# The first stage of a two-layer kernel reordered: image loads, squared sums, score weights and plane parts

**Profiler page.** How to read it: one execution, slowest core, us unless ns; L and a number is a source line. 1 busy time by engine, 2 the same in 40 slices (tenths; PEclk the granted TensorE clock), 3 DMA queues, 4 the chain that set the end, 5 groups by cost and what they waited for, 6 DMA issues and landing times.

```text
span 1876.6 us, 29918 instructions
## 1 busy us (share of the span) xinstructions
PE 1649.6 (88%) x11143; PEld 1018.5 (54%) x11143; DVE 1484.6 (79%) x2631; ACT 1033.4 (55%) x1544; POOL 596.7 (32%) x676
## 2 busy tenths in 40 slices
PE   7776878899889989389999999999999999999683
PEld 7751222699789989144444544445444454444342
DVE  5779999537766679889987998879988788884873
ACT  4379000133636155367777766677766776677620
POOL 2335878300256025424760130002280004000633
PEclk9897999999899999599999999999999999999897
DMA  6660363000000024000120021000132012000892
GB/s 159 252 163 23 93 151 87 8 1 1 1 1 2 1 72 116 3 1 1 23 57 1 13 34 34 12 1 23 24 80 57 1 57 62 7 12 19 296 377 104
DMA packets 132429, 114.03 MB, mean 61 GB/s; under 512 B 40384, under 2 KB 109376, under 8 KB 131744
## 3 DMA queue, kind: packets, MB, share of 16 engines
q1 hardware_dynamic: 128352, 108.00, 20.2%
q0 software_dynamic: 1536, 3.08, 0.5%
q10 hardware_dynamic: 2400, 1.03, 0.3%
HBM read 83.99 MB, written 21.88 MB: 56 GB/s over the span
## 4 chain that ended last, share of the span: by engine, by line
PE 67%; DVE 17%; issue 7%; ACT 6%; DMA 2%; POOL 1%; SPq 0%; POOLq 0%; DVEq 0%; ACTq 0%
PE PS L561 5%; PE PS L563 5%; PE PS L562 5%; PE PS L582 5%; PE PS L583 5%; PE PS L584 5%; PE PS L1467 5%; PE PS L1540 4%; PE PS L1549 4%; PE PS L543 4%; DVE U L1251 4%; PE PS L1700 3%; ACT Z L829 2%; DVE U L1308 2%; PE PS L531 2%
## 5 line engine op out<-in xcount | busy, mean ns | idle before, releaser
L826 ACT ACTIVATE Z<-PS,MI 128x1024 f32<-128x1024 f32 (+2 forms) x288 | 300.3, 1043 | 250.7 <-PE PS L563 221.3
L1033 DVE TENSOR_TENSOR DB<-Z 128x1024 f16<-128x1024 f32 (+2 forms) x288 | 333.4, 1158 | 100.9 <-ACT Z L829 51.7
L1013 DVE TENSOR_REDUCE MI<-PS 128x1 f32<-128x512 f32 (+2 forms) x576 | 356.8, 640 | 36.8 <-PE PS L543 20.2
L829 ACT ACTIVATE Z<-PS,MI 128x1024 f16<-128x1024 f32 (+2 forms) x288 | 298.5, 1037 | 0.0
L739 POOL TENSOR_SCALAR U<-U,Z 128x128 f32<-128x128 f32 x128 | 71.8, 576 | 323.0 <-DVE MI L1063 323.0
L756 POOL TENSOR_SCALAR Z<-U,Z 128x128 f32<-128x128 f32 x104 | 66.6, 652 | 338.9 <-PE PS L584 236.4
L1263 POOL TENSOR_TENSOR U<-A,U 128x1408 f32<-128x1408 f32 x45 | 142.3, 3209 | 42.6 <-PE PS L1672 22.1
L1251 DVE TENSOR_TENSOR U<-A,PS 128x1408 f32<-128x1408 f32 x99 | 152.9, 1616 | 3.3 <-PE PS L1666 3.2
L1672 PE MATMUL PS<-U 128*32 128x352 f32 x1152 | 112.7, 495 | 0.1
L582 PE MATMUL PS<-Z,A 128*128 128x512 f16 (+3 forms) x288 | 104.3, 362 | 6.2 <-ACT CST L837 6.2
L582 PE MATMUL PS<-Z,V 128*128 128x512 f16 (+3 forms) x288 | 104.0, 361 | 4.0 <-ACT CST L837 4.0
(11 more groups left out here) (437 smaller groups left out, 3595.1 us busy)
## 6 DMA issues: line engine op xcount, KB each, us to landing
V<-in_L_ffn_weight SPq DMA_DIRECT2D x16, 1024.0 KB, 11.4
U<-in_L_ffn_weight SPq DMA_DIRECT2D x14, 1024.0 KB, 14.6
A<-x_planes SPq DMA_DIRECT2D x24, 528.0 KB, 9.4
U<-in_x SPq DMA_DIRECT2D x16, 512.0 KB, 4.3
V<-in_x SPq DMA_DIRECT2D x4, 2048.0 KB, 14.0
Z<-in_x SPq DMA_DIRECT2D x16, 512.0 KB, 4.7
out<-U SPq DMA_DIRECT2D x16, 512.0 KB, 3.4
token_rows<-U SPq DMA_DIRECT2D x16, 512.0 KB, 3.9
```

What stands on the lines that cost most here:

```text
L826: act.activation(EX32[u % 2][:, 0:w], s, ACT.Exp, scale=SCALE / (QUP * KUP), bias=pb).then_inc(sem("ex_ev"), 1)
L829: act.activation(EHI[u % 3][:, 0:w], s, ACT.Exp, scale=SCALE / (QUP * KUP), bias=pb).then_inc(sem("hi_ev"), 1)
L1013: dve.tensor_reduce(bm[:, g % 2, t, k:k + 1], PS[:, 4 + chunk_no[c] % 2, 0:w], AX.X, ALU.max).then_inc(sem("ch_ev"), 1)
L1033: dve.tensor_tensor(ELO[u % 3][:, 0:w], EX32[u % 2][:, 0:w], EHI[u % 3][:, 0:w], ALU.subtract).then_inc(sem("lo_ev"), 1)
```

**Starting point.**

| what | value |
|---|---|
| time, median of 3 runs | 1873.72 us (1869.31 to 1873.76) |
| the profiled execution's own time | 1878.36 us |
| its span | 1876.6 us |
| TensorE busy | 1649.6 us (88%) |
| VectorE busy | 1484.6 us (79%) |
| ScalarE busy | 1033.4 us (55%) |
| GpSimd busy | 596.7 us (32%) |

**Task.**

```python
def _inorm(x, w, b):                       # per image, over H and W
    mu, var = mean(x), var(x)
    return (x - mu) * rsqrt(var + EPS) * w + b

def _fno_layer(x, conv_w, skip_w):         # spectral conv on a few modes + 1x1 skip
    ...                                    # rfft2 -> low modes * weights -> irfft2

def _L0_conv_ref(x, ...):                  # x: B=4, T=32, H=W=128
    xn = _inorm(x.reshape(B * T, 1, H, W), norm1_w, norm1_b)
    k, q, v = (_fno_layer(xn, cw, sw) for ... in "KQV")   # 32 heads each
    p_attn = softmax(q . k / sqrt(Hs * Ws))               # per batch and head, T x T
    p = _fno_layer(p_attn @ v, Pcw, Psw)
    a = _inorm(p + xa, attn_w, attn_b)
    ...                                    # two more spectral layers, m0 and m1
    return out

x = x + _L0_conv_ref(_gn(x), ...)          # _gn: zero mean, unit variance for each batch and
                                           # each 4 columns of W, over T, H and the 4 columns
t = tokens(x)
t = t + attention(layernorm(t)); t = t + expert_ffn(layernorm(t))
```

**Modification.** The constants' part `fh` and four image chunks are issued first, and the other constants after them; there are four chunk buffers in place of three. The squared sums are made for two chunks at a time by four matmuls in TensorE's four column groups (a sliding one-column constant PICK picks the row); the sums then lie in 32 rows with a column of the image for each element, so ScalarE copies them out, TensorE transposes them and VectorE rearranges them. The small broadcast parameters are issued on GpSimd's queue. The score weights CR and CI move from VectorE to GpSimd, and their transposes behind the second Fourier step. GpSimd makes the second and third bf16 part of the planes, and waits with them until A is scaled (`a_ready`). The load of the second copy of the images moves behind the loads of the modes, and its normalization into the first four value rounds.

```diff
-        XN = Uf[:, 0:3072].rearrange("p (c i w) -> p c i w", c=3, i=8)
-        XQ = Uf[:, 3072:5120].rearrange("p (c i w) -> p c i w", c=2, i=8)
+        XN = Uf[:, 0:4096].rearrange("p (c i w) -> p c i w", c=4, i=8)
+        XQ = Uf[:, 4096:8192].rearrange("p (c i w) -> p c i w", c=4, i=8)
+        SQ = Uf[:, 8192:8704]
+        PICK = Uf[:, 8704:8743]
...
         def plane_parts(pool):
 
-            pool.wait_ge(sem("consts_in"), 16)
             pool.wait_ge(sem("once_dve"), MADE["e"])
             for q in range(3):
                 p = P3[:, q, :]
                 pool.tensor_copy(EHZ[0:NH, q], p[:, 0:4 * MR].rearrange("p (r m) -> p r m", m=MR))
                 pool.tensor_copy(EHD[0:NH, q], p[:, 4 * MR:M].rearrange("p (r m) -> p r m", m=MR)).then_inc(sem("eh_pool"), 1)
+            pool.wait_ge(sem("consts_in"), 16 * 2)
             for j in range(3):
                 s = slice(NH * j, NH * j + NH)
                 pool.tensor_copy(SEL[s, :].rearrange("p (n t) -> p n t", t=T), ident[s, s].unsqueeze(2).broadcast_to([NH, NH, T]))
+            pool.wait_ge(sem("a_ready"), 1)
             for q in range(3):
                 pool.wait_ge(sem("eh_dve"), q + 1)
                 p = ER[:, q, :]
                 pool.tensor_copy(EHZ[NH:2 * NH, q], p[:, 0:4 * MR].rearrange("p (r m) -> p r m", m=MR))
                 pool.tensor_copy(EHD[NH:2 * NH, q], p[:, 4 * MR:M].rearrange("p (r m) -> p r m", m=MR)).then_inc(sem("eh_pool"), 1)
+            for q in range(3):
+                pool.wait_ge(sem("eh_pool"), 3 + q + 1)
+                for h, at in ((EHZ, slice(0, 4 * MR)), (EHD, slice(4 * MR, M))):
+                    ins = pool.tensor_tensor(h[2 * NH:3 * NH, q], ER[:, q, at].rearrange("p (r m) -> p r m", m=MR),
+                                             h[NH:2 * NH, q], ALU.subtract)
+            ins.then_inc(sem("once_pool"), 1)
+
+        def score_weights(pool, later):
+
+            ks, qs = headc[0:NH, 0:1], headc[0:NH, 1:2]
+            flat = V[0:NH, 4224:7488].rearrange("p (w m c) -> p w m c", w=3, c=2)
+            ar, ai, br, bi = flat[:, 0, :, 0], flat[:, 0, :, 1], flat[:, 1, :, 0], flat[:, 1, :, 1]
+            pool.wait_ge(sem("once_dve"), MADE["qkv"])
+            pool.tensor_tensor(T1, ai, bi, ALU.mult)
+            pool.tensor_scalar(CI, br, ks, None, ALU.add)
+            later(pool.tensor_scalar(CR, br, qs, None, ALU.mult))
+            pool.tensor_tensor(T2, ar, CI, ALU.mult)
+            pool.tensor_tensor(CI, CI, ai, ALU.mult)
+            later(pool.tensor_tensor(CR, CR, T1, ALU.add))
+            later(pool.tensor_tensor(CR, CR, T2, ALU.add))
+            later(pool.tensor_scalar(T1, ar, qs, None, ALU.add))
+            later(pool.tensor_tensor(T1, T1, bi, ALU.mult))
+            later(pool.tensor_tensor(CI, CI, T1, ALU.subtract))
+            for c in (CR, CI):
+                later(pool.tensor_scalar(c, c, 128.0, None, ALU.mult))
+                later(pool.tensor_scalar(c[:, 0:1], c[:, 0:1], 0.5, None, ALU.mult))
+                ins = pool.memset(c.rearrange("p (k x) -> p k x", x=LX)[:, 1:16, 0:1], 0.0)
+            ins.then_inc(sem("once_pool"), 1)
 
...
         @block.sync
         def _(sp):
-            sp.dma_start(CST[:], io["consts"]).then_inc(sem("consts_in"), 16)
-            for i in range(3):
+            sp.dma_start(fh_wide, io["consts"][:, fh_at:fh_at + 128]).then_inc(sem("xn_in0"), 16)
+            for i in range(4):
                 sp.dma_start(XN[:, i], x_nat[:, 8 * i:8 * i + 8, :]).then_inc(sem(f"xn_in{i}"), 16)
-            for c in range(3, 16):
-                sp.wait_ge(sem("f1_mm"), 2 * (c - 2))
-                sp.wait_ge(sem("xsq"), c - 2)
-                sp.dma_start(XN[:, c % 3], x_nat[:, 8 * c:8 * c + 8, :]).then_inc(sem(f"xn_in{c % 3}"), 16)
+            sp.dma_start(CST[:, 0:fh_at], io["consts"][:, 0:fh_at]).then_inc(sem("consts_in"), 16)
+            sp.dma_start(CST[:, fh_at + 128:], io["consts"][:, fh_at + 128:]).then_inc(sem("consts_in"), 16)
+            for c in range(4, 16):
+                sp.wait_ge(sem("f1_mm"), 2 * (c - 3))
+                sp.wait_ge(sem("xsq"), c - 3)
+                sp.dma_start(XN[:, c % 4], x_nat[:, 8 * c:8 * c + 8, :]).then_inc(sem(f"xn_in{c % 4}"), 16)
 
...
             sp.wait_ge(sem("e_out"), 48)
-            sp.wait_ge(sem("once_mm"), ONCE["ct"])
-            sp.wait_ge(sem("eh_dve"), 6)
-            for i in range(4):
-                sp.dma_start(V[:, 4096 * i:4096 * (i + 1)], x_img[:, 4096 * i:4096 * (i + 1)]).then_inc(sem("xi_in"), 16)
-
...
             for n in range(8):
                 load_modes(n // 4, n % 4)
+            sp.wait_ge(sem("once_mm"), ONCE["ct"])
+            sp.wait_ge(sem("once_pool"), BY_POOL_ONCE["eh"])
+            for i in range(4):
+                sp.dma_start(V[:, 4096 * i:4096 * (i + 1)], x_img[:, 4096 * i:4096 * (i + 1)]).then_inc(sem("xi_in"), 16)
...
             pool_steps = Steps(pool, sem("pool_step"))
+            for i, n in enumerate("KQPV"):
+                row = io[f"L0_conv_{n}sw"] if n == "P" else io[f"L0_conv_{n}sw"].rearrange("n a -> a n")
+                pool.dma_start(headw[:, i, :], row.broadcast_to([128, NH])).then_inc(sem("par_in"), 16)
+            for i, n in enumerate(PAR):
+                src = io[f"L0_conv_{n}"]
+                src = src if n.startswith("m") and n.endswith("sw") else src.unsqueeze(0)
+                pool.dma_start(PAR[n], src.broadcast_to([128, 1])).then_inc(sem("par_in"), 16)
+            score_weights(pool, pool_steps.later)
             plane_parts(pool)
+            pool.wait_ge(sem("once_pool"), BY_POOL_ONCE["eh"])
             pool.wait_ge(sem("xlt_ev"), 1)
             pool.wait_ge(sem("x_out"), 48)
...
             for c in range(16):
-                pe.wait_ge(sem(f"xn_in{c % 3}"), 16 * (c // 3 + 1))
+                pe.wait_ge(sem(f"xn_in{c % 4}"), 16 * (c // 4 + 1 + (c % 4 == 0)))
                 for q in range(2):
-                    half_forward(0, 2 * c + q, lambda j: XN[:, c % 3, 4 * q + j, :], "f1_ev")
-                pe.wait_ge(sem("xsq"), c + 1)
-                for j in range(8):
-                    mm = pe.matmul(PS[:, 4, 8 * c + j:8 * c + j + 128], XQ[:, c % 2, j, :], ones, start=True, stop=True)
-                mm.then_inc(sem("sq_mm"), 1)
-
-            pe.wait_ge(sem("once_dve"), MADE["c"])
-            for c, src in enumerate((CR, CI)):
-                for k in range(NLC):
-                    w = min(128, ML - 128 * k)
-                    mm = pe.transpose(PS[0:w, 5, 160 * c + 32 * k:160 * c + 32 * k + 32], src[:, 128 * k:128 * k + w], ident[0:NH, 0:NH])
+                    half_forward(0, 2 * c + q, lambda j: XN[:, c % 4, 4 * q + j, :], "f1_ev")
+                if c % 2:
+                    if c == 1:
+                        pe.wait_ge(sem("once_dve"), MADE["pick"])
+                    pe.wait_ge(sem("xsq"), c + 1)
+                    for j in range(4):
+                        i = c // 2
+                        mm = pe.matmul(PS[32 * j:32 * j + 32, 4, :], PICK[:, 7 - i:39 - i],
+                                       XQ[:, (c - 1 + j // 2) % 4, 4 * (j % 2):4 * (j % 2) + 4, :].rearrange("p i w -> p (i w)"),
+                                       start=i == 0, stop=i == 7)
+                    mm.then_inc(sem("sq_mm"), 1)
+
+            pe.wait_ge(sem("consts_in"), 16 * 2)
+            pe.wait_ge(sem("once_act"), BY_ACT_ONCE["sq"])
+            for n in range(4):
+                mm = pe.transpose(PS[:, 7, 128 * n:128 * n + 128], SQ[:, 128 * n:128 * n + 128], ident)
             mm.then_inc(sem("once_mm"), 1)
 
...
             forward(0, "f2_mm_x")
 
+            pe.wait_ge(sem("once_pool"), BY_POOL_ONCE["c"])
+            for c, src in enumerate((CR, CI)):
+                for k in range(NLC):
+                    w = min(128, ML - 128 * k)
+                    mm = pe.transpose(PS[0:w, 5, 160 * c + 32 * k:160 * c + 32 * k + 32], src[:, 128 * k:128 * k + w], ident[0:NH, 0:NH])
+            mm.then_inc(sem("once_mm"), 1)
...
-            for i, n in enumerate(PAR):
-                src = io[f"L0_conv_{n}"]
-                src = src if n.startswith("m") and n.endswith("sw") else src.unsqueeze(0)
-                act.dma_start(PAR[n], src.broadcast_to([128, 1])).then_inc(sem("w_in"), 16)
             for c in range(16):
-                act.wait_ge(sem(f"xn_in{c % 3}"), 16 * (c // 3 + 1))
-                if c >= 2:
-                    act.wait_ge(sem("sq_mm"), c - 1)
-                act.activation(XQ[:, c % 2], XN[:, c % 3], ACT.Square).then_inc(sem("xsq"), 1)
+                act.wait_ge(sem(f"xn_in{c % 4}"), 16 * (c // 4 + 1 + (c % 4 == 0)))
+                if c >= 4:
+                    act.wait_ge(sem("sq_mm"), (c - 4) // 2 + 1)
+                act.activation(XQ[:, c % 4], XN[:, c % 4], ACT.Square).then_inc(sem("xsq"), 1)
                 for k in range(2 * c, 2 * c + 2):
                     act.wait_ge(sem("f1_mm"), k + 1)
```

(77 more changed lines are left out.)

**After the run.** The kernel now needs 0.71% less time.

The changed kernel took 1859.9 us (median of 4 runs, 1858.24 to 1861.14) beside 1873.74 us for the kernel before (4 runs): a ratio of 0.9929, 95% interval 0.9909 to 0.9949, or 13.8 us saved. The span of the profiled execution is 1859.2 us.

The account below looks back on a forecast made before the run. The prediction took TensorE to bound the first stage until 72.2 us. With 25 to 26 us saved there and about 2 us added on the path, it summed to about 22 us saved: 1852 us, range 1844 to 1862.

Parts of the forecast that it names:

- both chains: First stage: TensorE's chunks bind until 72.2 us; VectorE's weight work, until 70.0 us, must also be out of the way.
- TensorE's and ScalarE's prices: First stage: 512-column squares about 0.9 us, TensorE about 2.25 us a chunk; ScalarE bounds at 2.32, about 2.45 with waits.
- The first chunk "near 7 us": Image load: no longer behind the constants, the first chunk should land near 7 us instead of 12.8.
- The stage's end "near 46 to 47 us": First stage: sixteen chunks in some 39 us, ending near 46 to 47 us instead of 72.2; 25 to 26 us saved.
- VectorE free at "44 to 48 us": VectorE's weight work: about 41 us after an earlier start and moved work, 44 to 48 with waits for GpSimd's casts.
- "About 2 us added" on the path: After the chunks: ScalarE's copy of the squared sums, four transposes and one more step add about 2 us.
- room elsewhere: Low parts, second image copy and normalization in the value rounds lie on engines that have room there.
- The forecast's way to be slower, the value stage: Value rounds: image load ahead of planes, ScalarE's columns before handovers; 5 us for each of six rounds gives about 1882 us.

**Why the prediction was right in its direction and 8 us too hopeful.**

The prediction was 1852 us (1844 to 1862), a gain of 22 us; the kernel took 1859.9 us beside 1873.74, a gain of 13.8 us.

- **The main cause of the gain:** in the kernel before two chains ended almost together in the first stage, TensorE's chunks at 72.2 us and VectorE's weight work at 70.0 us, and the change shortens both, so the scaling of A starts at 64.2 us instead of 78.4 and the kernel takes 13.8 us less. Both halves are needed. With the new squares put alone into the kernel before, TensorE was through with the chunks at 56.1 us and waited 14 us for VectorE; the time was 0.9988 of before (0.9969 to 1.0006). With the old squares put back into the changed kernel it was 1.0042, part of which is a wait of 6.9 us for the constant of ones, which now lands later; nothing of the gain was left. With the score weights and the third plane parts back on VectorE the scaling started at 73.2 us and the ratio was 0.9968. The prediction treated both chains, and that part held.
- **TensorE's and ScalarE's prices: right.** A set of four squares of 512 columns was put at 0.9 us and took 1.06; a chunk at ScalarE's pace was put at 2.45 us and took 2.38.
- **The first chunk "near 7 us": wrong.** It landed at 10.05 us and the second at 15.46, so putting the images first gained 2.9 us and not 6. Over the first 20 us the DMA engines had a mean busy share of 1.00 at 208 GB/s, with chunks, weights and constants together; that the other loads held the chunks back is argued from this, and no run left them out. The gain is about what no longer stands ahead of the first chunk: 485 KB of constants (549 KB before, 64 now), an estimated 2.3 us at 208 GB/s. The stage's end "near 46 to 47 us" was therefore out of reach: where the chunks alone held the statistics, they began at 52.2 us (with the score weights moved behind the scaling) and 51.2 us (with the rests moved there).
- **VectorE free at "44 to 48 us": the step that failed.** It was free at 56.9 us, and that set the end of the stage. The prediction took the 13.9 us of score weights off VectorE's queue as if GpSimd made them beside it at no cost, let VectorE start 6 us earlier, and added 3 to 7 us of waiting for GpSimd's first casts, which stand behind the score weights. VectorE started only 3.4 us earlier (13.66 us instead of 17.10), and the casts did not wait for the score weights: GpSimd was through with those at 40.4 us, before the planes were ready at 42.5. What cost the time is that while GpSimd worked, VectorE's products of 0.43 us took up to 1.58: its plane work, from its first weight step to the ready planes, took 28.9 us (13.66 to 42.53) instead of 19.3 (14.15 to 33.47 with the score weights back on VectorE). Then 2.2 us passed until the first cast was there and the six subtractions that make the rests could start, 1.8 us more than the two small steps between them take otherwise (0.4 us). The rests took 12.1 us beside GpSimd's casts instead of 7.1. That is 9.6 + 1.8 + 5.0 = 16.4 us lost for 13.9 taken off. With the score weights moved behind the scaling, so that GpSimd did nothing beside the planes, all products took 0.43 us and VectorE was free at 47.6 us, within the forecast. Of the 10 us by which the statistics began later than the stage's forecast end, VectorE's lateness thus holds 4.7 us (56.9 less 52.2) and the chunks the rest. With only the score weights back on VectorE the kernel took 1853.38 us beside 1873.94 (0.9887, 0.9858 to 0.9915), and its statistics began 2 us earlier. So the move of the score weights to GpSimd gained nothing: in the traces it costs 3.0 us at the scores, while the timed ratios, of separate sets of runs, have intervals that touch.
- **"About 2 us added" on the path, and room elsewhere: half right.** With VectorE late, the squared sums were there when it came to them, so copy and transposes cost next to nothing on the path. But the low parts (the second and third bf16 parts) on GpSimd were not free: they slowed VectorE's small steps beside the second Fourier step, one of 0.16 us to 1.46 just before the scores' inputs were copied. The lead shrank from 14.3 us at the scaling to 12.7 at the scores. About 0.9 us of that was lost by the time that step was done. The other 0.7 us were lost in TensorE's 33 transposes behind it, which took 6.58 us at a mean granted clock of 0.56 instead of 5.86 at 0.65, in both kernels mostly the lower level of 1.2 GHz, after 7.3 us of idle time instead of 6.7.
- **The forecast's way to be slower, the value stage: it did not come.** With ScalarE's normalization in it the six value rounds took 166.8 us in the profiled execution (168.6 to 335.4), 169.1 before (181.3 to 350.4); the 2.3 us between them have no cause that was tested here. Behind the rounds the code is unchanged and its part of the span differs by as much (1523.8 and 1526.2 us), so differences of 2 us at the end are not read here.

The Trainium skill, page "SBUF — State Buffer", section "SBUF: two separate sides", states that VectorE and GpSimd share one port pair to SBUF as an exclusive lock, held for a whole instruction by whichever starts first, and that a VectorE instruction with two SBUF inputs or in a two-port mode needs it. The traces agree: with the rests on GpSimd a two-input VectorE instruction of one element per partition took 2.33 us instead of 0.16 and ended within 0.03 us of GpSimd's, while a one-input TENSOR_SCALAR of that size right behind took 0.15 us. The Trainium skill's page "Perfetto Trace Analysis", section "Optimizing Scalar/DVE Operations", warns that moving work between the two might not help for this reason; the run with the score weights back on VectorE agrees, with statistics at 54.9 us instead of 56.9.

**What to carry to other kernels.**

When two engines' chains end within a few microseconds of each other (here 72.2 and 70.0 us), cost them both: a change to one alone shows nothing, as the new squares alone did. Price work that moves from VectorE to GpSimd not at zero but by what it does to the VectorE instructions beside it, two-input ones and copies from SBUF to SBUF above all, and move it only to where VectorE is idle or reads PSUM. And read a transfer's start by the bytes that share the queues with it: issuing it first gained 2.9 us of the 6 hoped for here, with weights and constants loaded in the same 20 us.

**What was not expected of the hardware.**

How far the exclusion goes was not expected: the time of a small VectorE instruction with two SBUF operands was set by GpSimd's instruction beside it, not by its own size. Beside GpSimd's 2.84 us subtraction a 128x1 product of two SBUF operands took 2.33 us, and 128x272 copies, four in 0.93 us otherwise, took 6.19; VectorE instructions that read PSUM kept their time (four 128x99 evacuations took 1.01 us beside GpSimd's work and 1.00 without). GpSimd pays as well: its first two scalar steps of 32x544 took 2.33 and 2.67 us beside VectorE's scalings of 32x2112 and its first products, and 1.70 and 1.69 us when they were moved behind the scaling. The same score weights took GpSimd 23.9 us in the changed kernel (16.49 to 40.41) and VectorE 13.9 us.
